# Moving a graph kernel's weight products into its first round

**Profile.** One profiled execution on the slowest core, in us unless ns is written; L12 is line 12 of the kernel. 1 busy time (PEld: TensorE's weight loads), 2 busy tenths in 40 slices (PEclk: granted clock), 3 DMA queues, 4 the chain that ended last, 5 costly groups with the idle time before them and its releaser, 6 DMA issues.

```text
span 1529.0 us, 30137 instructions
## 1 busy us (share of the span) xinstructions
PE 1452.3 (95%) x10506; PEld 1161.5 (76%) x10506; DVE 1236.1 (81%) x2930; ACT 1142.8 (75%) x2142; POOL 647.2 (42%) x873
## 2 busy tenths in 40 slices
PE   3679999999999999999999999999999999999995
PEld 1457887878787787878778787877887787888774
DVE  3578888888888888888888888888888888888753
ACT  1478878878887887887788788778877877877652
POOL 0033444444344444444444444544443454443442
PEclk8699999999999999999999999999999999999997
DMA  3010010010000001000000100000001001000000
GB/s 89 8 42 1 29 29 22 22 35 22 15 28 27 21 21 34 21 14 27 27 21 21 32 22 14 27 27 21 21 26 31 15 27 31 22 8 15 8 8 14
DMA packets 57671, 36.07 MB, mean 24 GB/s; under 512 B 2816, under 2 KB 53248, under 8 KB 57600
## 3 DMA queue, kind: packets, MB, share of 16 engines
q1 hardware_dynamic: 55728, 33.76, 7.6%
q10 hardware_dynamic: 1872, 1.38, 0.3%
HBM read 26.68 MB, written 8.45 MB: 23 GB/s over the span
## 4 chain that ended last, share of the span: by engine, by line
PE 88%; DVE 7%; ACT 2%; issue 2%; POOL 0%; ACTq 0%; DMA 0%; DVEq 0%; POOLq 0%
PE P L363 9%; PE P L481 9%; PE P L486 8%; PE P L487 7%; PE P L438 6%; PE P L450 4%; PE P L501 3%; PE P L498 3%; PE P L518 2%; PE P L516 2%; PE P L517 2%; PE P L515 2%; PE P L508 2%; PE P L494 2%; PE P L499 2%; PE P L524 2%
## 5 line engine op out<-in xcount | busy, mean ns | idle before, releaser
L909 POOL TENSOR_TENSOR ZH<-ZG,HT 128x512 f32<-128x512 f32 x160 | 205.5, 1284 | 489.4 <-ACT ZG L757 489.3
L904 POOL TENSOR_TENSOR HTL<-HT,HTH 128x512 fp32r<-128x512 f32 x160 | 205.2, 1286 | 222.6 <-DVE HTH L1135 191.5
L486 PE MATMUL P<-HTH,WHHH 128*128 128x512 f32 x480 | 219.3, 457 | 0.2
L487 PE MATMUL P<-HTH,WHHL 128*128 128x512 f32 x480 | 189.8, 395 | 0.0
L1083 DVE TENSOR_TENSOR SC<-P,ADJT 128x1024 f32<-128x1024 f32 x128 | 156.0, 1219 | 27.4 <-PE P L438 27.0
L757 ACT ACTIVATE ZG<-P,BRZ 128x512 f32<-128x512 f32 x160 | 109.8, 686 | 70.8 <-PE P L518 69.0
L738 ACT ACTIVATE SC<-SC 128x1024 f32<-128x1024 f32 x128 | 136.0, 1063 | 32.6 <-DVE SC L1083 31.2
L699 ACT ACTIVATE HA<-XA,SHIFT,RSTD 128x128 f32<-128x128 f32 x256 | 110.4, 488 | 51.6 <-POOL SHIFT L898 51.6
L752 ACT ACTIVATE R<-P,BRZ 128x512 f32<-128x512 f32 x160 | 109.1, 696 | 49.6 <-PE P L501 48.5
L1116 DVE SCALAR_TENSOR_TENSOR P<-P,BHH,R 128x512 f32<-128x512 f32 x160 | 119.1, 753 | 32.8 <-ACT R L752 31.5
L481 PEld LDWEIGHTS P<-A,H 128*128 128x128 f32 x1024 | 129.1, 192 | 21.5 <-ACT H L768 12.6
(11 more groups left out here) (120 smaller groups left out, 3811.2 us busy)
## 6 DMA issues: line engine op xcount, KB each, us to landing
XIN<-in_x SPq DMA_DIRECT2D x32, 256.0 KB, 3.1
ADJ<-in_adj SPq DMA_DIRECT2D x32, 256.0 KB, 2.9
CAP<-cap_dram SPq DMA_DIRECT2D x32, 256.0 KB, 3.4
out<-OUT SPq DMA_DIRECT2D x32, 256.0 KB, 2.5
SC<-in_w2t ACTq DMA_DIRECT2D x1, 320.0 KB, 3.0
B1R<-in_b1r ACTq DMA_DIRECT2D x1, 256.0 KB, 4.6
SC<-in_wiht ACTq DMA_DIRECT2D x1, 192.0 KB, 3.3
SC<-in_whht ACTq DMA_DIRECT2D x1, 192.0 KB, 4.8
```

The source lines that it names most:

```text
L486: pe.matmul(bank[:, :, :], WHHH[:, c, :], S.HTH[:, :, :], start=True, stop=False)
L487: pe.matmul(bank[:, :, :], WHHL[:, c, :], S.HTH[:, :, :], start=False, stop=False)
L904: pool.tensor_tensor(S.HTL[:, :, :], S.HT[:, :, :], S.HTH[:, :, :].bitcast(F32), ALU.subtract).then_inc(S.s_htl, 1)
L909: pool.tensor_tensor(S.ZH[:, :, :], S.ZG[:, :, :], S.HT[:, :, :], ALU.mult)\
```

**Old kernel.**

- median of 3 runs: 1533.13 us (1529.99 to 1533.31)
- the profiled execution: its own time: 1531.13 us
- its span in the trace: 1529.0 us
- TensorE (PE) busy: 1452.3 us, 95% of the span
- VectorE (DVE) busy: 1236.1 us, 81%
- ScalarE (ACT) busy: 1142.8 us, 75%
- GpSimd (POOL) busy: 647.2 us, 42%
- chain of waits, share by engine: PE 88%, DVE 7%, ACT 2%, issue 2%
- mean granted clock of TensorE: 0.979

**Task.**

```python
# L0: softmax attention, scores weighted by adj and masked
sim = (h @ W0) @ h.T * adj;  x = x + softmax(where(mask, sim, -1e30)) @ h
# L1: eight heads of 16, tanh of scores times adj
xt = h @ W1[head] + b1;  x = x + heads(tanh((xt @ C[head].T) @ xt.T * adj) @ xt)
# L2: five gated steps on A = (adj != 0)
for l in range(5):
    agg = A.T @ (h @ weight[l])
    gi = agg @ w_ih.T + b_ih;  gh = h @ w_hh.T + b_hh
    h = gru(gi, gh, h)          # sigmoid r, sigmoid z, tanh n
x = x + h * mask
# L3: graph convolution
x = x + adj @ (relu(layernorm(x)) @ W3) + b3
```

**Patch.** The weight transfers are packed: `w0`, `w1r` and `w3` come as one array (`square`), and the biases, `share` and `lower` as another (`small`). These two have a semaphore of their own (`s_early`), issued first, and the engines wait for them alone at the start. The other seven transfers go to tiles of the second slot (`R`, `ZG`, `ZH`, `H`) in place of the score tiles. The five products stand on TensorE after the first slot's similarities of round 0, in banks that the gated steps use later, the fifth in the bank of the first once that has been split. The copies and splits stand on VectorE after the first slot's maxima of round 0. On the queue of SyncE the transposed mask goes behind the write of the caps, and the first slot's adjacency ahead of the second slot's x.

```diff
-        N_WEIGHTS = 16 * 13
+        V_BANKS = [second.P[0], second.P[1], first.P[0], first.P[1], second.P[0]]
+        N_WEIGHTS = 16 * 7
...
             sp.dma_start(MASK, mask).then_inc(s_masks, 16)
-            sp.dma_start(MASKT_I, mask_t).then_inc(s_masks, 16)
             load_x(first, 0)
+            load_adj(first, 0)
             load_x(second, 0)
-            load_adj(first, 0)
             load_adj(second, 0)
             sp.wait_ge(s_caps, 1)
             sp.dma_start(cap_dram[:, :], CAPS).then_inc(s_caps_out, 16)
+            sp.dma_start(MASKT_I, mask_t).then_inc(s_masks, 16)
...
         def _(pe):
-            pe.wait_ge(s_weights, N_WEIGHTS)
-            for l in range(LAYERS):
-                bank = (second.P + first.P[3:])[l].rearrange("p b n -> p (b n)")
-                pe.matmul(bank[:, 0:3 * FEAT], W2T[:, l, :], WIHT, start=True, stop=True)\
-                    .then_inc(s_v_ps, 1)
             pe.wait_ge(s_ident, 1)
-            pe.wait_ge(s_vl, LAYERS)
-            pe.wait_ge(s_whhl, 1)
-            pe.wait_ge(s_c1l, 1)
+            pe.wait_ge(s_early, 32)
+            def weight_products(S, i):
+                if isinstance(i, int) and i == 0:
+                    pe.wait_ge(s_weights, N_WEIGHTS)
+                    for l in range(LAYERS):
+                        if l == LAYERS - 1:
+                            pe.wait_ge(s_vl, 1)
+                        bank = V_BANKS[l].rearrange("p b n -> p (b n)")
+                        pe.matmul(bank[:, 0:3 * FEAT], W2T[l], WIHT, start=True, stop=True)\
+                            .then_inc(s_v_ps, 1)
...
                 at(similarities, first, n - 2)
+                at(weight_products, first, n - 2)
                 at(turn_new, first, n - 3, 0)
...
         def _(act):
-            for dst, src in [(W2T, w2t), (WIHT, wiht), (WHHT, whht), (W0[:, :], w0),
-                             ...
-                act.dma_start(dst, src).then_inc(s_weights, 16)
-            act.wait_ge(s_weights, N_WEIGHTS)
+            act.dma_start(SMALL[:, :], small).then_inc(s_early, 16)
+            act.dma_start(SQUARE[:, :, :], square).then_inc(s_early, 16)
+            act.dma_start(WIHT, wiht).then_inc(s_weights, 16)
+            act.dma_start(second.ZH[:, :, :], w2t[:, 0:GROUP, :]).then_inc(s_weights, 16)
+            act.dma_start(second.H[:, 0:1, :], w2t[:, GROUP:LAYERS, :]).then_inc(s_weights, 16)
+            act.dma_start(WHHT, whht).then_inc(s_weights, 16)
+            act.dma_start(C1, c1).then_inc(s_weights, 16)
+            act.dma_start(B1R[:, :, :], b1r.partition_broadcast(128)).then_inc(s_weights, 16)
+            act.dma_start(B3[:, :], b3.partition_broadcast(128)).then_inc(s_weights, 16)
             act.wait_ge(s_brz, 1)
...
         def _(dve):
-            dve.wait_ge(s_masks, 32)
+            dve.wait_ge(s_masks, 16)
...
-            dve.wait_ge(s_weights, N_WEIGHTS)
-            dve.tensor_tensor(BRZ[:, :], BIH[:, :], BHH[:, :], ALU.add).then_inc(s_brz, 1)
-            ...
+            dve.wait_ge(s_early, 32)
+            dve.tensor_tensor(BRZ[:, :], BIH, BHH, ALU.add).then_inc(s_brz, 1)
+            def weights_high(S, i):
+                if isinstance(i, int) and i == 0:
+                    dve.wait_ge(s_masks, 32)
+                    dve.tensor_copy(MASKT[:, :], MASKT_I).then_inc(s_maskt, 1)
+                    dve.wait_ge(s_weights, N_WEIGHTS)
+                    dve.tensor_copy(WHHH[:, :, :], WHHT).then_inc(s_high, 1)
+                    dve.tensor_copy(C1H[:, :, :], C1).then_inc(s_high, 1)
+            def weights_low(S, i):
+                ...
+            def product_split(S, i, l):
+                if isinstance(i, int) and i == 0:
+                    dve.wait_ge(s_v_ps, l + 1)
+                    bank = V_BANKS[l]
+                    dve.tensor_copy(VH[:, l, :, :], bank[:, 0:3, :]).then_inc(s_vh, 1)
+                    dve.wait_ge(s_vh, l + 1)
+                    dve.tensor_tensor(VL[:, l, :, :], bank[:, 0:3, :], VH[:, l, :, :].bitcast(F32),
+                                      ALU.subtract).then_inc(s_vl, 1)
...
                 at(maxima, first, n - 2, 1)
+                at(weights_high, first, n - 2)
+                at(weights_low, first, n - 2)
+                at(product_split, first, n - 2, 0)
+                at(product_split, first, n - 2, 1)
+                at(product_split, first, n - 2, 2)
+                at(product_split, first, n - 2, 3)
+                at(product_split, first, n - 2, 4)
```

More of the change, by code:

```diff
@@ L168, in __init__, with build @@
         self.s_out = done("out")
-def build(nc, x, adj, mask, mask_t, w0, w1r, b1r, c1, share, lower, w2t, wiht, whht, bih, bhh, w3, b3, cap_dram, out):
+def build(nc, x, adj, mask, mask_t, square, small, b1r, c1, w2t, wiht, whht, b3, cap_dram, out):
     ctx = ExitStack()
@@ L181, in sem @@
             return ctx.enter_context(nc.semaphore(name))
-        W0 = sb("W0", [128, FEAT])
-        W1R = sb("W1R", [128, HEADS * HEAD])
+        SQUARE = sb("SQUARE", [128, 3, FEAT])
+        SMALL = sb("SMALL", [128, 6 + PAIR + 1])
+        W0, W1R, W3 = (SQUARE[:, k, :] for k in range(3))
+        BIH, BHH = SMALL[:, 0:3], SMALL[:, 3:6]
+        SHARE, LOWER = SMALL[:, 6:6 + PAIR], SMALL[:, 6 + PAIR:]
         B1R = sb("B1R", [128, GROUP * HEADS, HEAD])
@@ L187, in build @@
         C1L = sb("C1L", [128, TILES, 128], F32R)
[L188 to L191, removed]
         BRZ = sb("BRZ", [128, 3])
@@ L196, in build @@
         WHHL = sb("WHHL", [128, 3, FEAT], F32R)
-        W3 = sb("W3", [128, FEAT])
         B3 = sb("B3", [128, FEAT])
@@ L203, in build @@
         ZEROS = sb("ZEROS", [128, GROUP])
+        s_early = sem("s_early")
         s_weights = sem("s_weights")
         s_masks = sem("s_masks")
-        s_zero = sem("s_zero")
+        s_const = sem("s_const")
         s_ident = sem("s_ident")
-        s_half = sem("s_half")
         s_mask01 = sem("s_mask01")
@@ L217, in build @@
         s_vl = sem("s_vl")
[L218 to L221, removed]
+        s_high = sem("s_high")
+        s_low = sem("s_low")
         s_counted = sem("s_counted")
@@ L232, in build @@
         MASKT_I = first.CV[:, 3, :].bitcast(I32)
[L233 to L237, removed]
+        WIHT = second.R[:, 0:3, :].rearrange("p a n -> p (a n)")
+        WHHT = second.ZG[:, 0:3, :]
+        W2T = [second.ZH[:, l, :] for l in range(GROUP)] + [second.H[:, 0, :]]
+        C1 = second.H[:, 1:1 + TILES, :]
+        V_BANKS = [second.P[0], second.P[1], first.P[0], first.P[1], second.P[0]]
         def after(eng, semaphore, n):
@@ L421, in head_features_c @@
                 bank = S.C if t else S.D
+                if isinstance(i, int) and i == 0:
+                    pe.wait_ge(s_low, 2)
                 pe.wait_ge(S.s_xs, TILES * i + t + 1)
@@ L470, in turn_h2 @@
                 after(pe, S.s_x3, GROUP * i)
+                if isinstance(i, int) and i == 0:
+                    pe.wait_ge(s_vl, LAYERS)
+                    pe.wait_ge(s_low, 2)
                 turn(turned(S, 0), S.HA).then_inc(S.s_h2t_ps, 1)
@@ L874, in _ @@
         def _(pool):
[L875 to L879, removed]
+            pool.memset(ZERO, 0.0).then_inc(s_const, 1)
+            pool.memset(MINUS_HALF[:, :], -0.5).then_inc(s_const, 1)
+            pool.memset(EPSILON[:, :], EPS).then_inc(s_const, 1)
+            pool.memset(ZEROS[:, :], 0.0).then_inc(s_const, 1)
+            pool.wait_ge(s_const, 1)
             pool.affine_select(out=IDENT[:, :], in_=ZERO, compare_op=ALU.not_equal, fill=1.0,
@@ L882, in _ @@
                 .then_inc(s_ident, 1)
-            pool.wait_ge(s_half, 3)
-            pool.wait_ge(s_weights, N_WEIGHTS)
+            pool.wait_ge(s_const, 4)
             pool.wait_ge(s_ident, 1)
+            pool.wait_ge(s_const, 4)
             def scales(S, i, norm):
@@ L955, in _ @@
         def _(dve):
-            dve.wait_ge(s_masks, 32)
+            dve.wait_ge(s_masks, 16)
             dve.tensor_scalar(MASK01, MASK, 0.0, None, ALU.not_equal).then_inc(s_mask01, 1)
-            dve.tensor_copy(MASKT[:, :], MASKT_I).then_inc(s_maskt, 1)
             dve.wait_ge(s_mask01, 1)
             dve.tensor_scalar(CAPS, MASK01, TOP, NEG, ALU.mult, ALU.add).then_inc(s_caps, 1)
-            dve.wait_ge(s_weights, N_WEIGHTS)
-            dve.tensor_tensor(BRZ[:, :], BIH[:, :], BHH[:, :], ALU.add).then_inc(s_brz, 1)
@@ L964, in _ @@
[L964 to L978, removed]
@@ L979, in _ @@
-            dve.wait_ge(s_maskt, 1)
-            dve.wait_ge(s_whhl, 1)
-            dve.wait_ge(s_c1l, 1)
+            dve.wait_ge(s_early, 32)
+            dve.tensor_tensor(BRZ[:, :], BIH, BHH, ALU.add).then_inc(s_brz, 1)
+            def weights_high(S, i):
+                if isinstance(i, int) and i == 0:
+                    dve.wait_ge(s_masks, 32)
[3 more added lines that the diff above has]
+                    dve.tensor_copy(C1H[:, :, :], C1).then_inc(s_high, 1)
@@ new lines, in weights_low @@
+            def weights_low(S, i):
```

(27 more changed lines are left out.)

**Effect.** Run time went down by 0.88%.

The changed kernel takes 1519.27 us (median of 4 runs, 1516.5 to 1521.44), the kernel before 1532.03 us (4 runs): 12.8 us less. The ratio is 0.9912, with a 95% interval from 0.9898 to 0.9927, which is 11 to 16 us. The profiled execution (1516.5 us) is the fastest of the four, 2.8 us under their median; that of the kernel before (1531.13 us) is 0.9 us under its own. The forecast of 1523.8 us counted from 1533.1 us, the median of the three runs known then.

A forecast was written before the change was run, and what follows sets the result against it. TensorE (95% busy) bounds the unchanged steady rounds; a microsecond saved in the fill's dependent chain starts them a microsecond earlier. 11.9 us earlier statistics less 2.6 us on TensorE saves 9.3: 1533.1 - 9.3 = 1523.8 us, range 1519 to 1530.

The forecast's parts named there:

- When the statistics start: Fill, first slot: statistics need only two early transfers and x, so start at about 8.2 us, 11.9 us earlier.
- the two mask transfers ahead of x: SyncE's queue at the start: x took 6.9 and 7.3 us queued behind two masks; now one stands ahead.
- What is given back on TensorE: First attention: turning the exponentials waits behind the fifth product, which ends near 27.8 us; 2.6 us lost.
- What is given back on VectorE: First attention's add: moved work ends near 30.8 us, before the output at 31.8, so VectorE adds nothing.
- The split work: VectorE in the first round: 6.8 us of moved work and a mask copy of 0.2 us.
- The sum: Whole kernel: 11.9 - 2.6 = 9.3 us saved, from 1533.1 to 1523.8 us.
- The other side: Full rounds: phase or buffer addresses cost 0.6 us in each of sixteen, 1534 us; chances 0.12 within 0.2%, 0.05 slower.

**Why the prediction was right in its mechanism and wrong in its sum.**

**The main cause.** The kernel is faster because the first layer norm no longer waits, at the start, for all weights and for the products' splits. The chain through the first attention begins 14.7 us earlier (first statistics at 5.36 us instead of 20.07), the full rounds follow it and take as long as before (1350.5 us against 1350.8), and the median fell by 12.8 us. Both parts are shown by themselves. With the products and splits put back ahead of the statistics the kernel took 1530.8 us, which cannot be told from the kernel before. With them moved but all weights waited for, it took 1524.8 us. With both changed it took 1519.3 us. So about 6 us come from moving the work and 5.5 us from waiting for two transfers only. About 1 us is left for the packed transfers themselves, and the interval of that run allows anything from nothing to 2.8 us.

**The steps that failed.** The prediction had the statistics at 8.2 us, a price of 2.6 us on TensorE and none on VectorE. The runs showed 5.36 us, nothing on TensorE and 1.1 us on VectorE. The first is the largest error.

**When the statistics start.** The prediction took the loads of x, the input graphs, as they had landed before, 6.9 and 7.3 us after their issue, and set the statistics at 8.2 us, 11.9 us earlier than before. x of the first slot took 4.0 us, and the statistics started at 5.36, 14.7 us earlier: 2.8 us more. A landing time read among thirteen weight transfers was used for two queues whose order the change rewrote. The reason that the prediction gave, the two mask transfers ahead of x on its queue, is not borne out: with SyncE's queue alone in its old order, both masks ahead, x took 3.9 us. With the weights ahead of the early transfers on ScalarE's queue alone it took 4.2 us. Neither order by itself made it slow; the two together were not tried, and what did is open. The Trainium skill, "DMA: Bandwidth & Descriptors", section "Issuing engines are not separate DMA queues", says that transfers issued from both engines run on the same 16 DMA engines. These runs do not contradict it, but they do not measure it either.

**What is given back on TensorE.** The prediction had the five products delay the turning (transposing) of the attention's exponentials by 2.6 us, because the fifth waits for the first split on VectorE. It does wait for it: it started at 23.15 us, when that split had ended at 23.10. But the split was done 17.7 us after the statistics where the prediction has 18.2, and the fifth product took about 0.75 us and not 1.4, so that the turning started only 1.5 us later than with the products out of the way (23.90 against 22.42 us). The products also kept TensorE at work, and by the time of the turning its clock had risen: the turning took 0.60 us instead of 1.11 and the attention 1.16 instead of 2.08, which is 1.4 us back. With all moved work behind the attention the add of its result started at 26.39 us; with the products in front of it, and only four splits behind, at 26.34. The net cost on TensorE is nothing. The prediction left out that work put on TensorE can pay for itself by its clock.

**What is given back on VectorE.** The prediction said "VectorE therefore adds nothing", because the attention's output would come 1.0 us later than the last split (31.8 against 30.8 us). The output came earlier, for the reason just told, and the last split ends at 27.3 us; the add started at 27.44, and at 26.34 with four splits put behind it. VectorE adds the 1.1 us that the chain lost. The split work itself was sized well: 6.8 and 0.2 us were forecast, and it ran from 20.54 to 27.3 us. (From the maxima at 23.4 these 7.0 us lead to 30.4, not to 30.8; the conclusion is the same.)

**The sum.** Predicted 11.9 - 2.6 = 9.3 us; at the add of the attention it was 14.7 - 1.1 = 13.6 us. Both errors go the same way, and the median gained 12.8 us, 3.5 more than was predicted, at the very edge of the stated range. Behind the add the fill is played out under a changing clock: from there to GpSimd's first add of the output bias the eight profiled kernels took 126.3 to 129.3 us. The changed kernel's profiled run has the 126.3, the kernel before 127.0, so that part of its 14.7 us of span is luck.

**The other side.** The prediction named full rounds disturbed by phase or by buffer addresses as the strongest way to no gain. From the first to the last of those bias adds it took 1350.8 us before and 1350.5 after. This did not happen.

**What to carry to other kernels.**

At the start of a kernel whose rounds are full, ask of every wait whether the first operation of the chain needs it: here 14.7 us taken from ahead of the first statistics came out as 12.8 us of the time. Put the few transfers that the chain needs first on their queue, under a semaphore of their own (with three weight transfers ahead of them the statistics started 3.7 us later), and put weight preparation where the chain is on another engine; its price is then what stands between two links (1.1 us for 7 us of work). Don't carry a landing time over when the change rewrites what is in flight beside it.

**What the runs showed of the hardware.**

The granted clock of the first microseconds is not what its rows say. Windows of the changed kernel up to the end of the first slot's attention, and the stretch behind it (stretch, length, busy us of PE, PEld, DVE, ACT and POOL, granted clock, DMA share, GB/s):

```profile
0.00:16.40 16.40, 3.16 (x6) 1.22 (x6) 3.34 (x16) 3.51 (x6) 2.38 (x13) 1.00 0.64 192
16.40:22.10 5.70, 5.66 (x14) 3.89 (x15) 3.54 (x12) 1.44 (x7) 0.00 (x0) 1.00 0.08 30
22.10:28.90 6.80, 3.95 (x21) 2.49 (x19) 6.56 (x17) 0.79 (x3) 0.00 (x0) 1.00 0.05 13
28.90:52.80 23.90, 14.14 (x54) 10.06 (x54) 10.95 (x29) 9.97 (x19) 3.06 (x8) 0.51 0.04 12
```

The rows give 1.00, which is 2.4 GHz, up to 28.9 us. But the eight matmuls of the similarities took 2.08 us at 16.4 us, as they did in the kernel before (2.07 us) at a granted clock of 0.50, and four turning matmuls took 1.08 us at 11.8 us and 0.60 us at 23.9 us. So TensorE ran at 1.2 GHz until about 22 us, when it had been busy for 5.66 of 5.70 us, and the rows don't show it. The Trainium skill, "TensorE: Matmul & The Clock Gate", section "Part 1: The HAM clock gate (the "warmup" mystery)", says that the slow clock is the default and that activity releases it; the durations agree. The clock fell again when TensorE had nothing to do from 26.8 to 33.5 us: the last row has 0.51, and four turning matmuls at 33.5 us took 1.11 us. Read the clock of a start from durations.

The clock's course in the fill is as large as the smaller effects here. With four of the five splits put behind the attention the chain was 1.1 us ahead at the add and still at 43 us, and 1.9 us behind at the first bias add. It lost the 3.0 us in two stretches of the same work, which took 17.5 us at a granted clock of 0.60 against 16.0 us at 0.71, and 20.1 us at 0.91 against 18.6 us at 1.00. A gain of a microsecond or two in this part cannot be read from one total.
